# Two mixture-of-experts layers sort their tokens in two halves, with the second half's scatters among the first half's result transfers

**Profile.** One profiled execution on the slowest core, in us unless ns is written; L12 is line 12 of the kernel. 1 busy time (PEld: TensorE's weight loads), 2 busy tenths in 40 slices (PEclk: granted clock), 3 DMA queues, 4 the chain that ended last, 5 costly groups with the idle time before them and its releaser, 6 DMA issues. The chain is left out here.

```text
span 3672.0 us, 77507 instructions
## 1 busy us (share of the span) xinstructions
PE 2881.7 (78%) x28667; PEld 2042.6 (56%) x28667; DVE 2457.8 (67%) x7148; ACT 1970.0 (54%) x3803; POOL 1541.9 (42%) x1205
## 2 busy tenths in 40 slices
PE   2899999878857579998999999965654765958956
PEld 1677777655647556565455555543333445945636
DVE  6688888755657778956665656539983553567955
ACT  1577777644436646654554545444531743545737
POOL 3544544322257615500545454522321247815544
PEclk9999999989958789999999999977776857978968
DMA  4333333231112210000000000000006112210003
GB/s 135 55 55 54 56 54 55 36 104 49 48 38 76 85 54 11 2 1 1 2 2 2 2 2 2 2 1 15 21 23 186 42 33 63 67 44 36 2 27 101
DMA packets 103265, 150.91 MB, mean 41 GB/s; under 512 B 26266, under 2 KB 76524, under 8 KB 101756
## 3 DMA queue, kind: packets, MB, share of 16 engines
q1 hardware_dynamic: 91546, 123.11, 13.4%
q0 software_dynamic: 10912, 22.70, 1.9%
q10 hardware_dynamic: 434, 0.15, 0.0%
HBM read 81.13 MB, written 49.04 MB: 35 GB/s over the span
## 5 line engine op out<-in xcount | busy, mean ns | idle before, releaser
L458 DVE TENSOR_REDUCE MX<-banks 128x8 f32<-128x1152 f32 x128 | 173.2, 1353 | 102.8 <-PE banks L275 102.7
L2450 POOL TENSOR_TENSOR SM<-SM,RZ 128x1232 f32<-128x1232 f32 x64 | 143.9, 2248 | 194.1 <-DVE RZ L2492 192.9
L1714 POOL DMA_INDIRECT sorted_rows<-SRC,IDX x160 | 156.7, 979 | 129.7 <-DVE IDX L1843 83.1
L1727 POOL DMA_INDIRECT expert_results<-Y,DST x181 | 177.5, 981 | 79.6 <-issue 34.2
L427 POOL TENSOR_TENSOR KT<-KT,FL 128x512 f32<-128x512 f32 x64 | 81.6, 1275 | 303.1 <-DVE FL L447 303.1
L1496 PE MATMUL banks<-XC,WR 128*128 128x128 f32 x1448 | 196.5, 280 | 0.4 <-DVE XC L1917 0.2
L384 ACT COPY PT<-banks 128x384 f32<-128x384 f32 x384 | 170.3, 478 | 49.1 <-PE banks L285 45.4
L2434 ACT COPY PT<-banks 77x512 f32<-77x512 f32 x256 | 143.2, 583 | 89.7 <-PE banks L2353 86.8
L285 PE MATMUL banks<-sb_c_ident,SM 128*128 128x128 f32 x1152 | 182.8, 286 | 9.9 <-ACT PT L384 9.4
L2779 POOL TENSOR_TENSOR KQ<-T,EX 128x1024 f32<-128x1024 f32 x32 | 75.3, 2353 | 254.0 <-ACT EX L2760 254.0
L1496 PEld LDWEIGHTS banks<-XC,WR 128*128 128x128 f32 x1448 | 179.9, 195 | 2.7 <-ACT XC L1616 1.8
(11 more groups left out here) (571 smaller groups left out, 8697.0 us busy)
## 6 DMA issues: line engine op xcount, KB each, us to landing
FL<-RAW SPq DMA_DIRECT2D x512, 64.0 KB, 2.3
sorted_rows<-in_zeros_dram SPq DMA_DIRECT2D x33, 528.0 KB, 8.2
XR<-sorted_rows SPq DMA_DIRECT2D x181, 66.0 KB, 1.9
SRC<-expert_results SPq DMA_DIRECT2D x16, 512.0 KB, 7.2
T<-s4d_k_dram SPq DMA_DIRECT2D x8, 1024.0 KB, 10.1
weight_region<-in_l_ffn__wall_dram SPq DMA_DIRECT2D x1, 4112.0 KB
film_dram<-F SPq DMA_DIRECT2D x8, 512.0 KB, 2.9
FO<-film_dram SPq DMA_DIRECT2D x8, 512.0 KB, 4.4
```

The source lines that it names most:

```text
L458: nc.vector.tensor_reduce(MX[:, n % 2], sc, AXX, ALU.max).then_inc(s.mx, 1)
L1714: nc.gpsimd.indirect_dma_start(out=rows, out_offset=bass.IndirectOffsetOnAxis(ap=IDX[:, k, t:t + 1], axis=0), in_=SRC[:, t, k, :], in_offs ...
L1727: nc.gpsimd.indirect_dma_start(out=results, out_offset=bass.IndirectOffsetOnAxis(ap=DST[:, j % ST:j % ST + 1], axis=0), in_=Y[:, j % ST, : ...
L2450: nc.gpsimd.tensor_tensor(SM[:, t % 3], SM[:, t % 3], bc(RZ[:, t % 2, :].unsqueeze(2), [P, H, L]), ALU.mult).then_inc(s.nm, 1)
```

**Timings so far.**

- median of 3 runs: 3670.9 us (3669.11 to 3677.55)
- profiled execution, its own time: 3673.75 us
- its span: 3672.0 us
- busy: PE, DVE, ACT, POOL: 78%, 67%, 54%, 42%
- mean granted TensorE clock: 0.882
- GELU layer: first scatter, last scatter start at: 2983.9, 3065.0 us
- GELU layer: first send, last send start at: 3075.6, 3208.2 us
- last layer: first scatter, last scatter start at: 3535.0, 3574.9 us
- last layer: first send, last send start at: 3586.0, 3643.3 us

**Task.**

```python
def _L2_ffn_ref(x, Wg, W1, b1, W2, b2):
    xf = x.reshape(-1, D)
    probs = jax.nn.softmax(xf @ Wg, axis=-1)
    weights, indices = jax.lax.top_k(probs, 2)
    cw = jnp.zeros((T, E)).at[jnp.arange(T)[:, None], indices].set(weights)
    for e in range(E):
        y = jax.nn.gelu(xf @ W1[e] + b1[e], approximate=False) @ W2[e] + b2[e]
        out = out + y * cw[:, e:e + 1]
...
def _L3_ffn_ref(x, scale, centroids, up_w, down_w):
    xn = _rms_norm(x, scale)
    ids = jnp.argmin(_dist2(xn, centroids), axis=-1)
    for e in range(N_EXPERTS):
        a, g = jnp.split(jnp.einsum('bsd,dh->bsh', xn, up_w[e]), 2, axis=-1)
        y = jnp.einsum('bsh,hd->bsd', a * jax.nn.silu(g), down_w[e])
        out = jnp.where((ids == e)[..., None], y, out)
    return out + skip
...
x = _layernorm(x + _L2_ffn_ref(x, ...), axis=-1)
...
x = _layernorm(x + _L3_ffn_ref(x, ...), axis=-1)
```

**Modification.** For "gelu" and "gated" the tokens are split into two halves (`PARTS` = 2), each with its own counts, its own region of `sorted_rows` (the second begins `SPAN` rows after the first in each expert's stretch), its own table and padding, and `NP_` = `K*NB/2 + 7` tiles. `NT` becomes 78 and 46. `table` and `padding` of the first half run in the middle of VectorE's routing. GpSimd issues the first half's scatters ahead of the tile loop, and one scatter of the second half in each of the loop's first 32 (16) iterations. SyncE waits for the first half's scatters before tile 0 and for the second half's before tile `NP_`. Whoever needs the tables waits for both. "swiglu" keeps one part; there only the order of `padding` and the last `base` changes. `sorted_rows` and `expert_results` grow, and so does the clearing of `sorted_rows` earlier in the decoder (by two transfers).

```diff
-SORTED = 8 * ROWS + 8 * P
+SORTED = 8 * ROWS + 24 * P
 ROW = 132
-RESULTS = 2 * ROWS + (2 * B_ALL + 8) * P
+RESULTS = 2 * ROWS + (2 * B_ALL + 16) * P
...
-    NT = K * NB + NE - 1
+    PARTS = 1 if kind == "swiglu" else 2
+    NP_ = K * NB // PARTS + NE - 1
+    NT = PARTS * NP_
+    SPAN = ROWS // PARTS
+    OF = NPAIR // PARTS
...
-                sp.wait_ge(s.tab, 1)
+                sp.wait_ge(s.tab, PARTS)
                 at = held(nc.sync, RWI, 0, SORTED - P)
-                sp.wait_ge(E.moved, MOVED + 16 * K * NB)
                 for j in range(NT):
+                    if j % NP_ == 0:
+                        h = j // NP_
+                        sp.wait_ge(E.moved[h], MOVED[h] + 16 * K * NB // PARTS)
                     if j >= LD:
...
-                def move(gp):
-                    pool.wait_ge(s.cast, gp + 1)
-                    pool.wait_ge(s.src, 2 * gp + 2)
-                    if K == 2:
-                        pool.wait_ge(s.tag, gp + 1)
-                    elif gp == 0:
-                        pool.wait_ge(s.const, 2)
-                    for i in range(PB):
-                        t = gp * PB + i
-                        for k in range(K):
-                            nc.gpsimd.indirect_dma_start(out=rows, out_offset=bass.IndirectOffsetOnAxis(ap=IDX[:, k, t:t + 1], axis=0),
-                                                         in_=SRC[:, t, k, :], in_offset=None,
-                                                         bounds_check=SORTED - 1, oob_is_err=False).then_inc(E.moved, 16)
+                def scatter(n):
+                    t, k = divmod(n, K)
+                    gp = t // PB
+                    if n % (PB * K) == 0:
+                        pool.wait_ge(s.cast, gp + 1)
+                        pool.wait_ge(s.src, 2 * gp + 2)
+                        if K == 2:
+                            pool.wait_ge(s.tag, gp + 1)
+                        elif gp == 0:
+                            pool.wait_ge(s.const, 2)
+                    nc.gpsimd.indirect_dma_start(out=rows, out_offset=bass.IndirectOffsetOnAxis(ap=IDX[:, k, t:t + 1], axis=0),
+                                                 in_=SRC[:, t, k, :], in_offset=None,
+                                                 bounds_check=SORTED - 1, oob_is_err=False).then_inc(E.moved[gp // OF], 16)
...
-                for gp in range(NPAIR):
-                    move(gp)
+                EACH = K * NB // PARTS
+                for n in range(EACH):
+                    scatter(n)
                 if "pool" in copies:
-                    pool.wait_ge(s.tab, 1)
+                    pool.wait_ge(s.tab, PARTS)
                 for j in range(NT + 2):
                     for t in range(0 if j == 0 else j + AHEAD, min(j + AHEAD + 1, NT)):
                         if "pool" in copies:
                             if t % HELD == 0:
                                 es = held(nc.gpsimd, EJI, t, NE - 1)
                             stage(t, es[t % HELD])
+                    if PARTS == 2 and j < EACH:
+                        scatter(EACH + j)
                     if j >= 2:
                         send(j - 2)
...
-                    nc.vector.tensor_tensor(BASE[:, gp + 1, :], place_bank(gp)[:, PB, :], BASE[:, gp, :], ALU.add).then_inc(s.total, 1)
+                    if (gp + 1) % OF == 0:
+                        nc.vector.tensor_tensor(TOP[:, gp // OF, :], place_bank(gp)[:, PB, :], BASE[:, gp, :], ALU.add).then_inc(s.total, 1)
+                    else:
+                        nc.vector.tensor_tensor(BASE[:, gp + 1, :], place_bank(gp)[:, PB, :], BASE[:, gp, :], ALU.add).then_inc(s.total, 1)
...
+                def table(h):
+                    of = slice(h * NP_, (h + 1) * NP_)
+                    dve.wait_ge(s.total, (h + 1) * OF)
+                    nc.vector.tensor_tensor(CNT[:], TOP[:, h, :], BASE[:, h * OF, :], ALU.subtract).then_inc(s.cnt, 1)
...
+                    nc.vector.tensor_tensor(GE[:], bc(E.tileno[:, 0:NP_].unsqueeze(2), [P, NP_, NE]), bc(UPTO[:].unsqueeze(1), [P, NP_, NE]),
                                             ALU.is_ge).then_inc(s.ge, 1)
...
+                    nc.vector.tensor_scalar(RWI[:, of], RW[:, of], float(h * SPAN), None, ALU.add).then_inc(s.tab, 1)
...
+                def padding(h):
+                    of = slice(h * NP_, (h + 1) * NP_)
                     nc.vector.tensor_tensor(VEND[:], UPTO[:], NTL[:], ALU.subtract).then_inc(s.before, 1)
...
-                nc.vector.tensor_copy(BASE[:, 0, :], E.ebase)
+                for h in range(PARTS):
+                    nc.vector.tensor_scalar(BASE[:, h * OF, :], E.ebase, float(h * SPAN), None, ALU.add)
...
-                table()
+                    if (gp + 1) % OF == 0:
+                        table(gp // OF)
+                        padding(gp // OF)
                 if K == 2:
                     base(NPAIR - 1)
-                padding()
-                dve.wait_ge(s.far, 1)
```

More of the change, by code:

```diff
@@ L1377, in routed @@
         CN = sb("CN", [P, NE]); CNR = sb("CNR", [P, NE]); HALF = sb("HALF", [P, P]) if kind == "gated" else None
-        BASE = sb("BASE", [P, NPAIR + 1, NE]); POS = sb("POS", [P, PB, NE]); IND = sb("IND", [P, PB, NE])
+        BASE = sb("BASE", [P, NPAIR + 1, NE]); TOP = sb("TOP", [P, PARTS, NE]); POS = sb("POS", [P, PB, NE]); IND = sb("IND", [P, PB, NE])
         BOTH = sb("BOTH", [P, PB]); AT = sb("AT", [P, K, PB]); IDX = typed("IDX", [P, K, NB], mybir.dt.uint32)
@@ L1381, in routed @@
         VEND = sb("VEND", [P, NE]); DIFF = sb("DIFF", [P, NE])
-        GE = sb("GE", [P, NT, NE]); GS = sb("GS", [P, NT, NE]); EJ = sb("EJ", [P, NT]); RW = sb("RW", [P, NT])
+        GE = sb("GE", [P, NP_, NE]); GS = sb("GS", [P, NP_, NE]); EJ = sb("EJ", [P, NT]); RW = sb("RW", [P, NT])
         LIM = sb("LIM", [P, NT]); AWAY = sb("AWAY", [P, NT]); DUMP = sb("DUMP", [P, NT])
@@ L1682, in _ @@
                 if "act" in copies:
-                    act.wait_ge(s.tab, 1)
+                    act.wait_ge(s.tab, PARTS)
                 for j in range(NT + 2):
@@ L1854, in base @@
                             nc.vector.tensor_tensor(grp(R, g), grp(R, g), PS[:, 7, :].rearrange("p (b d) -> p b d", b=GB), ALU.add).then_inc(s.base, 1)
[L1856 to L1859, removed]
+                def table(h):
+                    of = slice(h * NP_, (h + 1) * NP_)
+                    dve.wait_ge(s.total, (h + 1) * OF)
+                    nc.vector.tensor_tensor(CNT[:], TOP[:, h, :], BASE[:, h * OF, :], ALU.subtract).then_inc(s.cnt, 1)
+                    dve.wait_ge(s.cnt, h + 1)
@@ L1860, in table @@
                     nc.vector.tensor_scalar(NTL[:], CNT[:], 63.5, 1.0 / P, ALU.add, ALU.mult).then_inc(s.nt0, 1)
-                    dve.wait_ge(s.nt0, 1)
+                    dve.wait_ge(s.nt0, h + 1)
                     nc.vector.tensor_scalar(NTL[:], NTL[:], MAGIC, None, ALU.add).then_inc(s.nt1, 1)
-                    dve.wait_ge(s.nt1, 1)
+                    dve.wait_ge(s.nt1, h + 1)
                     nc.vector.tensor_scalar(NTL[:], NTL[:], MAGIC, None, ALU.subtract).then_inc(s.ntile, 1)
-                    dve.wait_ge(s.ntile, 1)
+                    dve.wait_ge(s.ntile, h + 1)
@@ L1866, in table @@
                     nc.vector.tensor_tensor_scan(UPTO[:], ONES8[:], NTL[:], 0.0, ALU.mult, ALU.add).then_inc(s.upto, 1)
                     nc.vector.tensor_scalar(STEP[:], NTL[:], -float(P), float(ROWS), ALU.mult, ALU.add).then_inc(s.step, 1)
-                    dve.wait_ge(s.upto, 1)
-                    nc.vector.tensor_tensor(GE[:], bc(E.tileno[:, 0:NT].unsqueeze(2), [P, NT, NE]), bc(UPTO[:].unsqueeze(1), [P, NT, NE]),
+                    dve.wait_ge(s.upto, h + 1)
+                    nc.vector.tensor_tensor(GE[:], bc(E.tileno[:, 0:NP_].unsqueeze(2), [P, NP_, NE]), bc(UPTO[:].unsqueeze(1), [P, NP_, NE]),
@@ L1870, in table @@
                                             ALU.is_ge).then_inc(s.ge, 1)
[L1871 to L1884, removed]
@@ L1886, in padding @@
-                def padding():
+                    dve.wait_ge(s.ge, h + 1)
+                    dve.wait_ge(s.step, h + 1)
+                    nc.vector.tensor_tensor(GS[:], GE[:], bc(STEP[:].unsqueeze(1), [P, NP_, NE]), ALU.mult).then_inc(s.gs, 1)
+                    nc.vector.tensor_reduce(EJ[:, of], GE[:], AXX, ALU.add).then_inc(s.ej, 1)
+                    dve.wait_ge(s.gs, h + 1)
+                    nc.vector.tensor_reduce(RW[:, of], GS[:], AXX, ALU.add).then_inc(s.row0, 1)
+                    dve.wait_ge(s.ej, h + 1)
@@ new lines, in table @@
+                    nc.vector.tensor_scalar(EJ[:, of], EJ[:, of], float(NE - 1), None, ALU.min).then_inc(s.ejc, 1)
+                    dve.wait_ge(s.row0, h + 1)
+                    nc.vector.scalar_tensor_tensor(RW[:, of], E.tileno[:, 0:NP_], float(P), RW[:, of], ALU.mult, ALU.add).then_inc(s.row, 1)
+                    dve.wait_ge(s.ejc, h + 1)
+                    nc.vector.tensor_copy(EJI[:, of], EJ[:, of])
```

(35 more changed lines are left out.)

**Outcome.** Run time went up by 0.72%.

The changed kernel takes 3698.5 us (median of 9 runs, 3691.97 to 3705.35), the kernel before 3671.8 us (median of 10 runs): 26.7 us more, a ratio of 1.0072 with a 95% interval of 1.0061 to 1.0083. It is slower, by less than one per cent but clear of the interval.

A forecast was written before the change was run, and what follows sets the result against it. The GELU loop was taken as bound by TensorE and GpSimd, with scatters finding no room on GpSimd. GELU +20 and last layer +13 made +33 us, 3704; 4 us for TensorE's clock gave 3708 us, range 3692 to 3730.

The forecast's parts named there:

- GpSimd has no room for the scatters: Both tile loops: second-half scatters stay on GpSimd; 29 GELU iterations go from 1.90 to 3.17 us, +37; last layer +14.
- The loop starts 30 us earlier in the GELU layer and 11 us in the last: Start of both tile loops: first send at 3046 instead of 3076 us in GELU, at 3575 instead of 3586.0 in the last.
- The estimate of what the first half's table would add to the routing on VectorE: GELU layer's routing: with the first half's table and padding put in, tables stand at 3034 us instead of 3029.6.
- The sum of the GELU layer: GELU layer: 37 us for scatters in the loop plus 13 for 7 more tiles less 30 for earlier start, +20 us.
- The sum of the last layer: Last layer: 14 us for scatters in the loop plus 10 for 7 more tiles less 11 for earlier start, +13 us.
- A lower TensorE clock adds 4 us: GELU loop: TensorE, fed more slowly, might run at half clock; a tile then needs 3.8 us, more than 3.17; 4 us added.
- TensorE's pace: Tile loops with scatters in them: TensorE is fed at 60 to 75% of its pace, given as the clock risk's ground.

**Why the prediction was right, and where its terms were off.**

The measured time is 3698.5 us against 3671.8 before, 26.7 us or 0.72% slower. The prediction said 3708 us, 36 us more, in a range of 3692 to 3730.

**The main cause.** The split into halves needs a spare tile per expert in each half, 14 more tiles in the two layers, and every tile costs a full iteration. With nothing but those 14 tiles added the kernel before took 29 us more (ratio 1.0080), as much as the whole change. Against that stands what the halves win, as the first half's tiles can be loaded while the second half is being scattered (in the GELU layer from 3037 us on, and only from 3064 us in the kernel with the tiles alone): with the same 14 tiles, the tokens in halves and all scatters still ahead of the loop the kernel took 3681.1 us, 20 us less than with the tiles alone. Putting the second half's scatters into the loop gave 17 of these back. So the change is 29 us for tiles, less 20 for the halves, plus 17 for where the scatters stand, 26 us, and 26.7 were measured. With all scatters ahead and 12 of the extra tiles left out too the kernel took 3658.7 us, 0.34% less than the kernel before, but it would lose tokens under another routing.

**"GpSimd has no room for the scatters", right.** The prediction put an iteration of the GELU loop at 1.90 us and one with a scatter at 3.17. The trace shows 3.11 us for the 29 intervals with a scatter, and no gap of GpSimd longer than 0.31 us in them. That GpSimd sets this pace was tested: with its copy of weights moved to ScalarE the interval became 2.55 us, just the scatter's and the send's 1.27 each. The term was 0.06 us too large: the copies took 0.64 us on average there instead of the 0.73 of the kernel before, and the sends 1.03 instead of 0.99. The Trainium skill's page "GPSIMD Engine Reference", section "When to use GPSIMD", says that gathers and scatters can only go through GpSimd, whose cores write the descriptors; the trace agrees in so far as each of the 128-row scatters and sends held GpSimd for 0.97 us; no run issues one from another engine. The Trainium skill's page "DMA: Bandwidth & Descriptors", section "Anatomy of one DMA", calls the cost of generating descriptors small; the trace does not show that step by itself, but the measured 0.97 us per indirect transfer is what GpSimd had to spend, half of its iteration in the GELU layer.

**"The loop starts 30 us earlier in the GELU layer and 11 us in the last", nearly right.** The first send was forecast for 3046 us and came at 3047.3, 27.7 us earlier when counted from the first scatter. In the last layer it came 14.0 us earlier so counted. The estimate of what the first half's table would add to the routing on VectorE held: the last table stood at 3033 us, against a forecast of 3034 and 3029.6 before. This is VectorE's line of it (start us, duration us):

```profile
3033.14 0.18 DVE L1897 TENSOR_SCALAR RWI<-RW 128x39 int32<-128x39 f32 x1
```

**The sum of the GELU layer, right.** Forecast +20 us, measured +18.4: 29 x (3.11 - 1.90) = 35 us for scatters in the loop, 7 x 1.90 = 13 us for tiles, 28 us off for the early start, 2 us off as the intervals behind the last scatter were 1.85 us. In the forecast the scatters (37) and the early start (30) were each 2 us too large, and the two cancel. With only this layer in halves the kernel took 18 us more than before.

**The sum of the last layer, too large.** Forecast +13 us, measured +8.6. The early start was worth 14 us and not 11. The scatters in the loop cost nearly what was forecast: 13 x (2.55 - 1.51) = 13.5 us, not 14. The prediction took 1.45 us, the interval of the loop's first sends, for the whole loop; in the kernel before they had come 1.51 us apart over all of it, while VectorE waited 19 us there for results to land before it could reuse one of four buffers (us in total, times, longest us; from 3586 to 3643 us):

```profile
DVE DST L1910 <- DMA expert_results<-Y,DST: 19.0, 27, 2.1
```

Behind the last scatter the changed kernel's intervals were 1.46 us, which took another 1.5 us off, and the 7 tiles cost 10.5.

**"A lower TensorE clock adds 4 us", wrong.** The prediction feared 0.50, as in the routing. In the GELU loop TensorE was busy 13.99 of 20 us, less than the 16.03 of 20 at which the routing had run at a granted 0.50, and was granted 1.00, the upper of its two levels of 1.2 and 2.4 GHz. In the last layer it was granted 0.91 in a 20 us stretch with scatters, and the intervals stayed at the 2.55 us that GpSimd alone asks for (us, busy us and instructions of each engine, granted clock, DMA share, GB/s):

```profile
core 0: us, PE busy (x) PEld busy (x) DVE busy (x) ACT busy (x) POOL busy (x), PEclk, DMA share, GB/s
3600.00:3620.00 20.00, 14.02 (x102) 13.07 (x101) 6.42 (x24) 10.69 (x22) 15.12 (x17) 0.91 0.26 78
```

The busy share of a stretch is no guide to the clock here. Without this term the forecast would have been 3704. The prediction's own intervals put TensorE's pace at 57 to 60% of its old one (1.45 of 2.55, 1.90 of 3.17), not at 60 to 75%; nothing else rests on that.

**What was not forecast.** The kernel before with 14 more tiles lost 29 us, not the 24 that 1.90 and 1.5 us a tile make; the extra shows in slightly longer intervals in the last layer (1.56 instead of 1.51 us) and in GELU's later first send. Why they were longer was not tested. And the prediction counted the early start against the scatters without seeing the holes: the changed GpSimd stands still for 10.2 + 6.5 us in the GELU layer and 13.0 us in the last with scatters left to issue, because its program has the wait for the tables and the first send ahead of them. With all scatters ahead these holes shrank to 4.6 and 0.3 us, and the kernel was 17 us faster.

**What to carry to other kernels.**

Moving work of an engine into a loop that the same engine already fills doesn't overlap it with anything; it changes only how long that engine stands still, so count its idle time before and after, and put what has no dependence ahead of what waits. When a sort is split in parts, count the padding first: one spare tile per expert and part, times the full iteration. Splitting paid here only when both were undone, with the scatters kept together and one tile more than before in each layer instead of seven, and then by 0.34%, in a kernel that is right for this routing of the tokens and not for every one.

**What the runs showed of the hardware.**

An indirect DMA of 128 rows held GpSimd for 0.97 us (median), whether it moved rows of 528 or of 512 bytes. A second indirect DMA started 0.30 us after the end of the first; behind a copy the gap was 0.17 us. The scatters landed 2.3 us (median) after their issue in the kernel before, SyncE's loads of tiles in 1.9 us; for the sends the trace gives no landing time. TensorE kept a granted clock of 1.00 at 14 of 20 us busy in the changed kernel's GELU loop, while in the kernel before the routing ran at 0.50 with 16 of 20 us busy.
